# Layer 2 attention in units of half a head: 1024 queries, maxima 44 banks ahead

**Profile.** How to read it: one execution, slowest core, us unless ns; L and a number is a source line. 1 busy time by engine, 2 the same in 40 slices (tenths; PEclk the granted TensorE clock), 3 DMA queues, 4 the chain that set the end, 5 groups by cost and what they waited for, 6 DMA issues and landing times. The chain is left out here.

```text
span 1806.2 us, 25671 instructions
## 1 busy us (share of the span) xinstructions
PE 1273.7 (71%) x7519; PEld 833.9 (46%) x7520; DVE 1025.2 (57%) x2215; ACT 722.0 (40%) x1390; POOL 443.8 (25%) x434
## 2 busy tenths in 40 slices
PE   7929966799999999999986229007889989970000
PEld 3528854444444444444334117006778878860000
DVE  2472252798999899899716774003444444442443
ACT  1313333067777777777761103003434444430000
POOL 2303222000000000000001067771220121137776
PEclk9859988589999999999997559557999999995555
DMA  7010022915335433543001023325443444473333
GB/s 240 0 56 0 0 76 101 204 30 113 71 68 94 108 68 73 92 105 68 1 6 29 0 92 113 114 102 148 138 150 119 123 140 145 138 253 100 113 111 96
DMA packets 109982, 171.42 MB, mean 95 GB/s; under 512 B 20853, under 2 KB 84185, under 8 KB 108378
## 3 DMA queue, kind: packets, MB, share of 16 engines
q1 hardware_dynamic: 53078, 92.94, 21.1%
q10 hardware_dynamic: 44548, 44.06, 7.8%
q0 software_dynamic: 12288, 33.57, 5.9%
HBM read 89.50 MB, written 78.64 MB: 93 GB/s over the span
## 5 line engine op out<-in xcount | busy, mean ns | idle before, releaser
L989 DVE TENSOR_REDUCE row_max<-banks 128x1 f32<-128x402 f32 x1024 | 505.3, 566 | 54.9 <-PE banks L911 53.7
L968 ACT ACTIVATE probs<-banks 128x512 f32<-128x512 f32 x832 | 430.1, 606 | 186.4 <-PE banks L922 186.4
L911 PE MATMUL banks<-k_stack,q_stack 48*128 48x402 f32 x1024 | 331.5, 422 | 34.5 <-DMA k_stack<-keys_hi 21.2
L922 PE MATMUL banks<-q_stack,k_stack 49*128 49x512 f32 x832 | 316.0, 455 | 9.5 <-ACT probs L968 9.2
L911 PEld LDWEIGHTS banks<-k_stack,q_stack 48*128 48x128 f32 x1024 | 186.0, 195 | 263.9 <-DVE row_max L989 224.1
L934 PE MATMUL banks<-probs,v_head 128*32 128x512 f32 x1664 | 227.9, 629 | 0.0
L922 PEld LDWEIGHTS banks<-q_stack,k_stack 49*128 49x128 f32 x832 | 141.8, 187 | 41.2 <-ACT probs L968 38.9
L1019 POOL TENSOR_TENSOR xn<-out_turned,recip 128x256 f32<-128x256 f32 x16 | 9.9, 621 | 603.4 <-DVE recip L979 603.4
L1271 POOL DMA_INDIRECT slot_rows_d<-xn_row,idx x128 | 129.2, 1009 | 102.2 <-issue 101.9
L1662 POOL DMA_INDIRECT rows_y<-expert_rows_d,idx_y x128 | 129.3, 1010 | 56.1 <-issue 38.7
L1509 PE MATMUL banks<-ident,slot_rows 128*128 128x128 f32 x300 | 49.7, 290 | 120.5 <-DMA slot_rows<-slot_rows_d 117.0
(11 more groups left out here) (300 smaller groups left out, 2107.3 us busy)
## 6 DMA issues: line engine op xcount, KB each, us to landing
slot_rows_d<-zero_rows SPq DMA_DIRECT2D x50, 512.0 KB, 9.4
slot_rows<-slot_rows_d ACTq DMA_DIRECT2D x76, 256.0 KB, 2.8
expert_rows_d<-e_y ACTq DMA_DIRECT2D x74, 256.0 KB, 2.2
e_gu_raw<-in_w1gu SPq DMA_DIRECT2D x28, 352.0 KB
q_stack<-queries_hi SPq DMA_DIRECT2D x64, 128.0 KB, 5.7
k_stack<-keys_hi SPq DMA_DIRECT2D x64, 104.0 KB, 7.2
expert_rows_d<-zero_rows SPq DMA_DIRECT2D x25, 256.0 KB, 3.7
e_down_raw<-in_w1down SPq DMA_DIRECT2D x28, 176.0 KB
```

Source lines behind the costliest of these rows:

```text
L911: pe.matmul(bank[MBANK + piece % 4][:, 0:KW], QS[h % STACKS][UP:UP + ROW_M, t * P:(t + 1) * P], KS[h % STACKS][UP:UP + ROW_M, keys:keys + ...
L922: pe.matmul(bank[x % SBANKS][:], KS[h % STACKS][0:n, c * P:(c + 1) * P], QS[h % STACKS][0:n, qb * BLK:(qb + 1) * BLK], start=True, stop=Tr ...
L968: s.activation(PB[user % PBS][:, qb * BLK:(qb + 1) * BLK], bank[x % SBANKS][:], ACT.Exp, scale=1 / HD ** 0.5).then_inc(exp_ready, 1)
L989: v.tensor_reduce(mx[:, e // 2, 2 * (e % 2) + half:2 * (e % 2) + half + 1], bank[MBANK + piece % 4][:, 0:KW], AX_X, ALU.max).then_inc(mx_u ...
```

**Timings so far.**

| what | value |
|---|---|
| median of 3 runs (lowest, highest) | 1813.57 us (1805.94, 1832.4) |
| the profiled execution: its own time, its span | 1807.89 us, 1806.2 us |
| granted TensorE clock, mean of the span | 0.841 |
| busy over the span: PE, DVE, ACT, POOL | 1273.7, 1025.2, 722.0, 443.8 us |

**Reference program.**

```python
def _L1_xattn_ref(query, key, value, Wq, bq, Wk, bk, Wv, bv, Wo, bo):
    ...
    scores = jnp.einsum('bhqd,bhkd->bhqk', Q, K) * scale
    attn = jax.nn.softmax(scores, axis=-1)
    out = jnp.einsum('bhqk,bhkd->bhqd', attn, V)
    ...
def reference(x, ctx_1024, ...):
    x = x + jnp.tanh(g_xattn[0]) * _L0_xattn_ref(_layernorm(x, axis=-1), ctx_1024, ...)
    x = x + jnp.tanh(g_ffn[0]) * _L0_ffn_ref(_layernorm(x, axis=-1), ...)
    x = x + jnp.tanh(g_xattn[1]) * _L1_xattn_ref(_layernorm(x, axis=-1), ctx_1024, ctx_1024, ...)
    x = x + jnp.tanh(g_ffn[1]) * _L1_ffn_ref(_layernorm(x, axis=-1), ...)
    return x
```

**Patch.** A unit is now half a head, 1024 queries: 32 maxima, 26 scores, 13 value products of 256 columns in one half of bank 7's columns, one `finish`, one scaling. The maxima run 44 banks ahead. TensorE issues a score first, then one or two maxima, then at most one value product. The probabilities are 8 buffers of 1024 columns in place of 4 of 2048. A later stack is loaded in two parts, one after each of the two units' maxima. Work and order in the other stages are as they were.

```diff
--- before.py
+++ after.py
@@ -815,14 +815,21 @@
 KEYS_OF = (0, KW, 2 * KW - 2, 3 * KW - 4)
 ROW_M = 48
 UP = 64
-NE = 2 * NT
-NX = NB * KT
+UNITS = 2 * NH
+UT = NT // 2
+UW = T // 2
+UB = UW // BLK
+NM = 4 * UT
+NX = UB * KT
 STACKS = 3
-PBS = 4
+PBS = 8
 SBANKS = 3
 MBANK = 3
-LEAD = NE + 6
-PV_LAG = 4
+MBANKS = 4
+LEAD = NM + 12
+PV_LAG = 3
+FIRST_LAG = 6
+FINISH_LAG = 5
 CLEARS = 3
 
 
@@ -833,12 +840,12 @@
         k = Core(nc, ctx)
         QS, KS = zip(*stacks)
         VH = [k.sb(f"v_head{i}", [P, KT, 32]) for i in range(3)]
-        PB = [k.sb(f"probs{i}", [P, T]) for i in range(PBS)]
-        mx = k.sb("row_max4", [P, NT, 4])
+        PB = [k.sb(f"probs{i}", [P, UW]) for i in range(PBS)]
+        mx = k.sb("row_max4", [P, UT, 4])
         mneg = k.sb("row_max_neg", [P, 32], F32R)
         mturn = [k.sb(f"row_max_turned{i}", [P, 32]) for i in range(2)]
-        OT = [k.sb(f"out_turned{i}", [P, NT, 32]) for i in range(2)]
-        rec = [k.sb(f"recip{i}", [P, NT, 1]) for i in range(2)]
+        OT = [k.sb(f"out_turned{i}", [P, UT, 32]) for i in range(2)]
+        rec = [k.sb(f"recip{i}", [P, UT, 1]) for i in range(2)]
         stack_loaded = [k.sem(f"a_stack_loaded{i}") for i in range(STACKS)]
         vh_ready = k.sem("a_vh_ready")
         mx_ready = k.sem("a_mx_ready")
@@ -858,154 +865,154 @@
         with nc.Block() as block:
             @block.sync
             def _(sp):
-                def load_stack(h):
+                def load_stack(h, r):
                     rows = slice(h * HD, (h + 1) * HD)
-                    for r in (0, UP):
-                        for i, part in enumerate((0, 0, 1)):
-                            sp.dma_start(QS[h % STACKS][r + i * HD:r + (i + 1) * HD, :].bitcast(F32),
-                                         q_d[part][rows, :]).then_inc(stack_loaded[h % STACKS], 16)
-                        for i, part in enumerate((0, 1, 0)):
-                            sp.dma_start(KS[h % STACKS][r + i * HD:r + (i + 1) * HD, :].bitcast(F32),
-                                         k_d[part][rows, :]).then_inc(stack_loaded[h % STACKS], 16)
-
-                def put_max(h):
-                    sp.wait_ge(mt_ready, h + 1)
-                    row = QS[h % STACKS][ROW_M:ROW_M + 1, :].bitcast(F32).rearrange("o (t g q) -> o t g q", g=4, q=32)
+                    for i, part in enumerate((0, 0, 1)):
+                        sp.dma_start(QS[h % STACKS][r + i * HD:r + (i + 1) * HD, :].bitcast(F32),
+                                     q_d[part][rows, :]).then_inc(stack_loaded[h % STACKS], 16)
+                    for i, part in enumerate((0, 1, 0)):
+                        sp.dma_start(KS[h % STACKS][r + i * HD:r + (i + 1) * HD, :].bitcast(F32),
+                                     k_d[part][rows, :]).then_inc(stack_loaded[h % STACKS], 16)
+
+                def put_max(u):
+                    sp.wait_ge(mt_ready, u + 1)
+                    h, half = divmod(u, 2)
+                    row = QS[h % STACKS][ROW_M:ROW_M + 1, half * UW:(half + 1) * UW].bitcast(F32)
+                    row = row.rearrange("o (t g q) -> o t g q", g=4, q=32)
                     for quarter in range(4):
                         sp.dma_start(row[:, :, quarter, :],
-                                     mturn[h % 2][32 * quarter:32 * quarter + NT, :]).then_inc(mrow_loaded[h % 2], 16)
+                                     mturn[u % 2][32 * quarter:32 * quarter + UT, :]).then_inc(mrow_loaded[u % 2], 16)
 
                 for h in range(STACKS):
-                    load_stack(h)
+                    for r in (UP, 0):
+                        load_stack(h, r)
                 sp.wait_ge(clear.ready, 1)
                 done = clear.total - CLEARS * (NH - STACKS)
                 for i in range(done):
                     clear.dma(sp, i)
-                put_max(0)
-                for h in range(1, NH):
-                    put_max(h)
-                    if h + STACKS - 1 < NH:
-                        sp.wait_ge(exp_ready, NX * h)
-                        load_stack(h + STACKS - 1)
-                        for i in range(CLEARS):
-                            clear.dma(sp, done)
-                            done += 1
+                for u in range(UNITS):
+                    put_max(u)
+                    h, half = divmod(u, 2)
+                    if h >= 1 and h + STACKS - 1 < NH:
+                        if half == 0:
+                            sp.wait_ge(exp_ready, 2 * NX * h)
+                        load_stack(h + STACKS - 1, 0 if half else UP)
+                        if half:
+                            for i in range(CLEARS):
+                                clear.dma(sp, done)
+                                done += 1
                 assert done == clear.total
                 for i in range(STACKS):
                     sp.wait_ge(stack_loaded[i], 192 * len(range(i, NH, STACKS)))
                 for i in range(2):
-                    sp.wait_ge(mrow_loaded[i], 64 * NH // 2)
+                    sp.wait_ge(mrow_loaded[i], 64 * NH)
 
             @block.tensor
             def _(pe):
-                def row_max(m, half):
-                    h, e = divmod(m, NE)
-                    t, part = divmod(e, 2)
-                    if half == 0:
-                        if e == 0:
-                            pe.wait_ge(stack_loaded[h % STACKS], 192 * (h // STACKS + 1))
-                    piece = 2 * m + half
-                    if piece >= 4:
-                        pe.wait_ge(mx_used, piece - 3)
-                    keys = KEYS_OF[2 * part + half]
-                    pe.matmul(bank[MBANK + piece % 4][:, 0:KW], QS[h % STACKS][UP:UP + ROW_M, t * P:(t + 1) * P],
-                                   KS[h % STACKS][UP:UP + ROW_M, keys:keys + KW], start=True, stop=True).then_inc(mx_ready, 1)
+                def row_max(m):
+                    u, e = divmod(m, NM)
+                    h, half = divmod(u, 2)
+                    t, part = divmod(e, 4)
+                    t += half * UT
+                    if e == 0 and half == 0:
+                        pe.wait_ge(stack_loaded[h % STACKS], 192 * (h // STACKS + 1))
+                    if m >= MBANKS:
+                        pe.wait_ge(mx_used, m - MBANKS + 1)
+                    keys = KEYS_OF[part]
+                    pe.matmul(bank[MBANK + m % MBANKS][:, 0:KW], QS[h % STACKS][UP:UP + ROW_M, t * P:(t + 1) * P],
+                              KS[h % STACKS][UP:UP + ROW_M, keys:keys + KW], start=True, stop=True).then_inc(mx_ready, 1)
 
                 def scores(x):
-                    h, i = divmod(x, NX)
-                    c, qb = divmod(i, NB)
+                    u, i = divmod(x, NX)
+                    h, half = divmod(u, 2)
+                    c, b = divmod(i, UB)
                     if i == 0:
-                        pe.wait_ge(mrow_loaded[h % 2], 64 * (h // 2 + 1))
+                        pe.wait_ge(mrow_loaded[u % 2], 64 * (u // 2 + 1))
                     if x >= SBANKS:
                         pe.wait_ge(exp_ready, x - SBANKS + 1)
                     n = ROW_M + 1
+                    tok = half * UW + b * BLK
                     pe.matmul(bank[x % SBANKS][:], KS[h % STACKS][0:n, c * P:(c + 1) * P],
-                              QS[h % STACKS][0:n, qb * BLK:(qb + 1) * BLK], start=True, stop=True).then_inc(score_ready, 1)
+                              QS[h % STACKS][0:n, tok:tok + BLK], start=True, stop=True).then_inc(score_ready, 1)
 
                 def values(user):
-                    h, c = divmod(user, KT)
+                    u, c = divmod(user, KT)
                     if c == 0:
-                        pe.wait_ge(vh_ready, h + 1)
-                        if h:
-                            pe.wait_ge(ot_ready, h)
-                    pe.wait_ge(exp_ready, NB * user + NB)
+                        pe.wait_ge(vh_ready, u // 2 + 1)
+                        if u:
+                            pe.wait_ge(ot_ready, u)
+                    pe.wait_ge(exp_ready, UB * user + UB)
                     probs = PB[user % PBS][:].rearrange("p (t q) -> p t q", q=P)
+                    cols = slice((u % 2) * UW // 4, (u % 2 + 1) * UW // 4)
                     for g in range(4):
-                        last = pe.matmul(bank[7][32 * g:32 * g + 32, :], VH[h % 3][:, c, :],
+                        last = pe.matmul(bank[7][32 * g:32 * g + 32, cols], VH[u // 2 % 3][:, c, :],
                                          probs[:, :, 32 * g:32 * g + 32], start=c == 0, stop=c == KT - 1)
                     last.then_inc(pv_done, 1)
 
                 for m in range(LEAD):
-                    for half in range(2):
-                        row_max(m, half)
-                x = 0
+                    row_max(m)
+                m = LEAD
                 chunks = 0
-                for m in range(LEAD, NE * NH + LEAD):
-                    until = min((m - LEAD + 1) * NX // NE, NX * NH)
-                    for half in range(2):
```

(71 more changed lines are left out.)

**Estimate beforehand.** VectorE was taken to set the attention's pace, 0.556 us per maximum. Start -2, middle +8 and end -15 sum to -9, clock +3: from 1807.9 to 1802 us, between 1784 and 1823 in 8 of 10 cases.

**After the run.** The kernel now needs 21.0% more time.

| | before | after |
|---|---|---|
| median | 1819.65 us (1802.13 to 1832.4) | 2194.36 us (2190.32 to 2213.38) |
| ratio | | 1.2105, 95% interval 1.2054 to 1.2156 |
| profiled execution: span, mean granted clock | 1806.2 us, 0.841 | 2201.6 us, 0.657 |

The change makes the kernel 21% slower. From the first maximum to the last score the attention took 602.7 us before (327.43 to 930.1) and 996.4 us after (324.43 to 1320.8): +393.7, of +395.4 in the two spans. The whole loss lies there.

A forecast was written before the change was run, and what follows sets the result against it.

The forecast's parts named there:

- Bursts of half the columns let VectorE wait less, a head costs 34.9 us.: Middle of the attention: half-column bursts give back about half of VectorE's waiting; a head goes from 35.6 to 34.9 us.
- The clock costs +3 us at the start.: Before the first scores: TensorE idles with its clock at 0.5 and may get the full clock later, +3 us.
- The way to slower: a fixed cost of 416 small value products.: Attention: turning the array per product makes TensorE the limit, about 38 us a head, 1845 us; slower by over 2%: 0.07.
- 0.75 us alone: Value products in the slower case: 416 bursts at 0.75 us each in place of 208 at 1.1 us.
- The first scores come only 2 us earlier, since the DMA of the maxima stands behind the clears.: Attention start: maxima ready some 15 us earlier, but their DMA queues behind eleven clears; scores at about 363, -2 us.
- The end saves 15 us.: After the last maximum: scores still owed fall from 62 to 36, at 0.59 us each on ScalarE, -15 us.
- VectorE's waits fall by half.: Middle of the attention: of 2.75 us waiting per head, about half is given back, -1.4 us.
- +0.7 us a head: Middle of the attention: a second finish and second turn of the maxima cost VectorE about +0.7 us per head.
- the -1.4 us: Middle of the attention: saving per head from VectorE waiting about half as long for TensorE.
- +8: From first scores to last maximum: 980 maxima left, 534 us, where 945 took 526 us, +8 us.

**Why the prediction was wrong.**

The main cause: the change left TensorE at 1.2 GHz for the whole attention, because it spaced out the value products (the probabilities times the values). With one word changed in the kernel after, so that all value products that are due stand together (four at each change of unit, half a head) and not one between two scores, the kernel took 1848.05 us in place of 2194.36, and the granted clock in the windows of 50 us between 400 and 900 us went from 0.50 to between 0.93 and 0.99. Start, lead, sizes and numbers of products stayed. That is 346 of the 375 us lost. At the low clock TensorE, 99% busy, sets the pace at 0.942 us per maximum; VectorE, which set it at 0.556, waits 310 us for it between 450 and 1200 us.

- *Bursts of half the columns let VectorE wait less, a head costs 34.9 us.* This step of the prediction failed. It priced the middle with rows measured at a clock of 0.97 to 1.00 and took the clock as given. The clock was an outcome of the very order that the change removed: in the trace of the kernel before it fell six times in the attention, at changes of head, and was back each time within 1 us of the end of the two value products that stood there back to back. The measured head costs 60.3 us (64 x 0.942).
- *The clock costs +3 us at the start.* The prediction saw the clock only there. With the standstill filled by products that nobody reads, the attention started at the full clock and lost it 3 us later, and the kernel took 2204.28 us; with the maxima 76 banks ahead again, in place of 44, and no standstill it took 2191.69. Neither the start nor the lead brings the time back.
- *The way to slower: a fixed cost of 416 small value products.* The side was right and the mechanism wrong. The kernel before with each product cut into two of 256 columns, one right behind the other, took 1810.18 us, beside 1819.82 for the kernel before. It priced a half at 0.75 us alone, without a row for it; at the full clock it holds TensorE 0.57 us, against 1.00 for a whole, so the fixed part is there but small.
- *The first scores come only 2 us earlier, since the DMA of the maxima stands behind the clears.* Right: from the first maximum to the first score 36.3 us (324.43 to 360.69) against 37.7.
- *The end saves 15 us.* Right at the full clock: with the products together, from the last maximum to the last score 23.1 us (926.0 to 949.1) against 38.6 before (891.5 to 930.1). At the low clock, in the kernel after, it took 38.1 (1282.7 to 1320.8), and the gain was gone.
- *VectorE's waits fall by half.* Not even at the full clock. With the products together a maximum comes every 0.577 us (450 us, 780 maxima), 36.9 us a head, against 35.6 before. Its waits are 40.3 us, 0.052 per maximum (before 37.9 us, 0.043), and the small turns and inversions, now twice per head, take 25.7 / 780 = 0.033 per maximum (11.0 + 5.1 + 5.1 + 4.5 us) against 19.0 / 881 = 0.022. What was foreseen for these, +0.7 us a head, is right; the -1.4 us was not there. From the first score to the last maximum this run took 570.3 us (355.7 to 926.0) against 526.3 (365.2 to 891.5), +44 where the prediction had +8. Its clock fell 14 times in the attention, where it fell six times before, so a part of this may be the clock again; how much was not tried.

The 28 us that are left between 1848 and before are not resolved by the runs (ratio 1.016, from 0.995 to 1.037). In the two profiled executions, 38.7 us apart, the attention takes 629.5 us from the first maximum to the last score (319.6 to 949.1) against 602.7, and the stage behind it 59.4 us from the last score to its reciprocal against 40.8; there the clock was 0.50 from 958 us to the stage's end at 1008, where before it had been 1.00 up to 968 of 971 us. That this caused the difference was not tried.

What failed can be read as a rule: the profile's rows of durations hold only for the order in which they were measured, if the clock depends on that order. The sign was in the trace: six short falls of the clock in the attention of the kernel before, each at a change of head and each over within 1 us of the end of the same kind of pair of products (one at 408.7 us, over by 412):

```profile
408.10 3.41 PE L934 MATMUL banks<-probs,v_head 128*32 128x512 f32 x16
```

```profile
408.00:409.00 1.00, 1.00 (x10) 0.37 (x12) 1.00 (x4) 0.86 (x2) 0.00 (x0) 0.69 1.06 131
409.00:410.00 1.00, 1.00 (x8) 0.21 (x4) 0.55 (x2) 0.00 (x0) 0.00 (x0) 0.50 0.89 107
412.00:413.00 1.00, 1.00 (x15) 0.41 (x11) 0.93 (x2) 0.88 (x2) 0.00 (x0) 1.00 0.80 205
```

**What to carry to other kernels.**

Before moving TensorE's work about, find in the trace what it did each time the granted clock rose, and keep that: a denser-looking, more even interleave can take away the only stretch that brings the clock back, as it did here (0.97 to 1.00 before, 0.50 after). Where wide products must be cut, keep the pieces together in time; finer interleaving is worth what it saves in waits, here at most the 38 us that VectorE waited between 400 and 890 us, and puts a factor of two at stake. A TensorE that is 99% busy at clock 0.50 is a finding in itself, so read the clock beside the busy share.

**What the runs showed of the hardware.**

- A busy TensorE does not by itself get the full clock: 49.74 of 50 us busy at 0.50 (700 to 750 us of the kernel after), and 0.50 from the first maximum at 324 to beyond the last score at 1321 us. The Trainium skill, page "TensorE: Matmul & The Clock Gate", section "What's actually happening", says that "the default state is throttled, and activity releases the throttle", by how busy TensorE was of late. Read so that any issued work counts as activity, this would have put the kernel after at the full clock soon after 361 us, and near the 1848.05 us that it took with the clock back. This case's trace does not agree with that reading (0.50 to 1321 us, 2194.36 us), and the measurement decides.
- What TensorE did before the clock rose, at 1.2 GHz: one product of 1.0 us, 0.7 us of scores and maxima, one product, and so on, did not raise it in any of the 32 units; nor did 6 us of scores and maxima alone (366 to 372 us in the kernel before). Two of 1.9 us with 1.0 us between (at one change of head three), two pairs (1.6 and 1.8 us) with 0.7 us between, two back to back, and four (3.64 us) did. The added products that nobody reads, 128 rows by 128 columns without a break, did so too (at 351 us). The value products work on 128 rows and, by four column groups, all columns; a score works on 49 rows and a maximum on 48 others, and the two often run side by side. Whether the rows are what counts was not tried, and why the one kind of work raises the clock and the other does not stays open.
- The full clock can be lost as easily: what the added products gave was lost in scores and maxima alone (362.3 to 365 us, behind a standstill of 2.15 us), while one product of 256 columns every 1.2 to 1.3 us went with the full clock throughout (402 to 414 us with the products together at the changes of unit).
